# A new order of every engine's instructions in a four-unit graph network kernel

**Profile.** How to read it: one execution, slowest core, us unless ns; L and a number is a source line. 1 busy time by engine, 2 the same in 40 slices (tenths; PEclk the granted TensorE clock), 3 DMA queues, 4 the chain that set the end, 5 groups by cost and what they waited for, 6 DMA issues and landing times.

```text
span 135.4 us, 3062 instructions; the slowest of 8 cores (134.7 to 135.4 us)
## 1 busy us (share of the span) xinstructions
PE 128.9 (95%) x1072; PEld 127.2 (94%) x1072; DVE 99.9 (74%) x337; ACT 91.7 (68%) x242; POOL 51.2 (38%) x69
## 2 busy tenths in 40 slices
PE   6989999999999999999999999999999999999950
PEld 6979999999999999999999999999999999999950
DVE  0369999598997779777999798075895989613682
ACT  3666989877797867989876674444699696645100
POOL 1000014987431478659395414941220263710000
PEclk9999999999999999999999999999999999999995
DMA  3999910000000310000000000000000000000022
GB/s 113 155 322 236 310 52 5 0 5 0 0 1 5 48 30 0 5 2 2 0 0 5 2 0 0 5 0 0 0 7 0 0 0 0 5 0 0 5 77 77
DMA packets 3423, 4.99 MB, mean 37 GB/s; under 512 B 592, under 2 KB 1744, under 8 KB 3408
## 3 DMA queue, kind: packets, MB, share of 16 engines
q1 hardware_dynamic: 3408, 4.79, 13.8%
HBM read 4.26 MB, written 0.53 MB: 35 GB/s over the span
## 4 chain that ended last, share of the span: by engine, by line
PE 86%; DMA 5%; DVE 4%; ACT 1%; SPq 1%; issue 1%; DVEq 0%; ACTq 0%
PE bank L571 10%; PE bank L564 10%; PE bank L565 10%; PE bank L548 7%; PE bank L543 7%; PE bank L544 7%; PE bank L538 6%; PE bank L627 5%; PE bank L743 5%; DMA At_f<-adjT 5%; PE bank L663 3%; PE bank L664 3%; DVE x_nat L1040 2%; PE bank L731 2%; PE bank L732 1%; PE bank L733 1%
## 5 line engine op out<-in xcount | busy, mean ns | idle before, releaser
L1126 POOL TENSOR_TENSOR t_lo<-hT,t_hi 128x256 fp32r<-128x256 f32 x16 | 11.7, 741 | 34.0 <-ACT t_hi L795 34.0
L1130 POOL TENSOR_TENSOR rstd<-rstd,neg_half 128x2 f32<-128x2 f32 x12 | 8.5, 708 | 21.6 <-DVE rstd L1034 21.5
L564 PE MATMUL bank<-adjT_hi,n_hi 128*128 128x256 f32 x64 | 16.4, 282 | 0.0
L565 PE MATMUL bank<-adjT_lo,n_hi 128*128 128x256 f32 x64 | 16.2, 279 | 0.0
L961 DVE TENSOR_TENSOR n_lo<-bank,n_hi 128x256 fp32r<-128x256 f32 x24 | 9.9, 419 | 6.9 <-ACT n_hi L795 6.7
L795 ACT ACTIVATE n_hi<-bank 128x256 fp32r<-128x256 f32 x24 | 9.2, 383 | 5.1 <-PE bank L664 2.8
L571 PE MATMUL bank<-adjT_hi,n_lo 128*128 128x256 f32 x64 | 12.1, 282 | 0.0
L565 PEld LDWEIGHTS bank<-adjT_lo,n_hi 128*128 128x128 f32 x64 | 12.1, 189 | 0.0
L564 PEld LDWEIGHTS bank<-adjT_hi,n_hi 128*128 128x128 f32 x64 | 12.1, 189 | 0.0
L543 PE MATMUL bank<-m_hi,w_hi 128*128 128x256 f32 x40 | 12.0, 303 | 0.0
L961 DVE TENSOR_TENSOR q_lo<-bank,q_hi 128x256 fp32r<-128x256 f32 x24 | 10.1, 421 | 1.8 <-ACT q_hi L795 1.1
(11 more groups left out here) (168 smaller groups left out, 478.8 us busy)
## 6 DMA issues: line engine op xcount, KB each, us to landing
At_f<-adjT SPq DMA_DIRECT2D x4, 256.0 KB, 6.5
A_f<-adj SPq DMA_DIRECT2D x1, 1024.0 KB, 10.1
late_raw<-late_w SPq DMA_DIRECT2D x1, 576.0 KB, 11.1
x_in<-x SPq DMA_DIRECT2D x2, 256.0 KB, 4.0
out<-x_nat SPq DMA_DIRECT2D x4, 128.0 KB, 1.7
w_raw<-w_w SPq DMA_DIRECT2D x1, 256.0 KB, 7.6
dinv_row<-dinv_scratch SPq DMA_DIRECT2D x1, 256.0 KB, 4.6
u_raw<-u_w SPq DMA_DIRECT2D x1, 128.0 KB, 6.6
```

The costliest lines, as they stand in the source:

```text
L564: pe.matmul(b1, n_hi[k][:, c, :], mat_hi[:, c, own], start=start and c == 0, stop=False)
L565: pe.matmul(b1, n_hi[k][:, c, :], mat_lo[:, c, own], start=False, stop=False)
L1126: pool.tensor_tensor(t_lo[k][:, own], hT[u][:], t_hi[k][:, own].bitcast(F32), ALU.subtract)\
```

**Timings so far.**

| | before |
|---|---|
| median of 3 runs | 137.96 us (137.12 to 139.85) |
| the profiled execution's own time | 137.18 us |
| its span, slowest core (all: 134.7 to 135.4) | 135.4 us |
| TensorE matmul busy | 128.9 us, 95% |
| TensorE weight load busy | 127.2 us, 94% |
| VectorE busy | 99.9 us, 74% |
| ScalarE busy | 91.7 us, 68% |
| GpSimd busy | 51.2 us, 38% |
| granted TensorE clock, by core | 0.990 to 1.000 |

**Task.**

```python
def step(h, _):                                   # layer 0, five steps
    m_in = jnp.einsum('nm,bmd->bnd', adj, h)      # in and out matrix are both adj
    av = jnp.concatenate([m_in, m_in], axis=-1)
    u3 = h @ u3_w.T + u3_b
    z = jax.nn.sigmoid(av @ w3_w.T + w3_b + u3)
    r = jax.nn.sigmoid(av @ w4_w.T + w4_b + u3)
    hv = jnp.tanh(av @ w5_w.T + w5_b + (r * h @ u5_w.T + u5_b))
    return ((1.0 - z) * h + z * hv, None)
# layer 1: xs = [X, adj hops 1 and 2, twice]; relu(concat(xs) @ Theta1 + bias)
# layer 2: A = exp(8 tanh(Q K^T / sqrt(D) / 8)) * adj, rows divided by their sum; A @ x @ v
# layer 3: Chebyshev of order 3 on L = -(dinv A dinv): x W0 + Lx W1 + (2 L(Lx) - x) W2 + bias
x = _layernorm(x + _L0_gnn_ref(x, adj, adj, ...))
x = _layernorm(x + _L1_gnn_ref(x, adj, adj, ...))
x = _layernorm(x + _L2_gnn_ref(x, adj, ...))
x = _layernorm(x + _L3_gnn_ref(x, adj, ...))
```

**Patch.** All of the starts are planned anew; the planner now lets a ready GpSimd operation begin ahead of a VectorE operation that still waits. Nothing in the functions is touched: the diff changes the planner's durations (for matmul passes, turns and the last norm) and the two tables of starts, and with them the order of instructions on TensorE, ScalarE, VectorE and GpSimd. The operations, their waits and their tiles stay. Of the tables the last products and the last norm are shown (the numbers after a stage are the starts of u0 to u3); the others change in the same manner.

```diff
-PASS, TURN = 120, 165
+PASS, TURN = 117, 218
...
-    "BN": [("norm stats", "dve", 420, "norm_steps", "bank1"),
-           ("norm moments", "dve", 150, "norm_steps", "norm_steps"),
-           ("norm std", "act", 70, "norm_steps", "norm_steps"),
+    "BN": [("norm stats", "dve", 390, "norm_steps", "bank1"),
+           ("norm moments", "dve", 210, "norm_steps", "norm_steps"),
+           ("norm std", "act", 180, "norm_steps", "norm_steps"),
            ("norm recip", "dve", 70, "rstd", "norm_steps"),
-           ("norm normed", "dve", 540, "normed", "rstd")],
+           ("norm normed", "dve", 640, "normed", "rstd")],
...
-    "B hi0": {31: (123709, 128437, 127033, 124189)}, "B hi1": {31: (122785, 129157, 126553, 125389)},
-    "B lo0": {31: (124669, 128917, 127513, 124909)}, "B lo1": {31: (125149, 129637, 127753, 125869)},
-    "B seed": {31: (117687, 123510, 123246, 120683)}, "B x": {31: (120549, 127993, 126109, 123265)},
+    "B hi0": {31: (124240, 127984, 127048, 125176)}, "B hi1": {31: (123772, 128686, 126580, 125644)},
+    "B lo0": {31: (124708, 128452, 127516, 126112)}, "B lo1": {31: (124942, 129154, 127750, 126346)},
+    "B seed": {31: (117854, 119468, 121052, 120260)}, "B x": {31: (120648, 120204, 123328, 121988)},
...
-    "norm stats" 32: (125585, 130073, 128279, 126305), "norm moments" 32: (126132, 130620, 128826, 126852),
-    "norm std" 32: (126410, 130898, 129104, 127130), "norm recip" 32: (126725, 131120, 129326, 127542),
-    "norm normed" 32: (127002, 131317, 129523, 127739)
+    "norm stats" 32: (125372, 129584, 128180, 126776), "norm moments" 32: (125889, 130101, 128697, 127806),
+    "norm std" 32: (126227, 130439, 129035, 128144), "norm recip" 32: (126559, 130951, 129974, 128570),
+    "norm normed" 32: (127166, 131148, 130311, 128907)
```

More of the change, by code:

```diff
@@ L218 @@
 PLAN = {
[71 rows of a table removed]
-    "norm moments": {20: (70743, 74332, 81613, 80754), 24: (89122, 88775, 95476, 98067), 28: (105875, 109901,
-    113772, 115201), 32: (126132, 130620, 128826, 126852),}, "norm n_hi": {20: (72943, 76412, 83818, 82626), 28:
-    (107747, 112299, 116272, 117380),}, "norm n_lo": {20: (73420, 76889, 84295, 84995), 28: (110074, 112776, 117202,
-    117902),}, "norm normed": {20: (72303, 75772, 83178, 81986), 24: (91474, 90007, 96708, 99951), 28: (107107,
-    111659, 115548, 116740), 32: (127002, 131317, 129523, 127739),}, "norm recip": {32: (126725, 131120, 129326,
@@ L295 @@
-    127542),}, "norm rstd": {20: (71453, 75042, 82448, 81256), 24: (90744, 89277, 95978, 98808), 28: (106377,
-    110909, 114787, 116010),}, "norm stats": {20: (70231, 73612, 81101, 79978), 24: (88390, 88005, 94964, 97555),
-    28: (105363, 109389, 113260, 114689), 32: (125585, 130073, 128279, 126305),}, "norm std": {32: (126410, 130898,
-    129104, 127130),}, "norm summed": {20: (69769, 73150, 80419, 79516), 24: (87670, 87335, 94502, 96158), 28:
-    (104388, 108622, 112493, 113922),}, "norm var_eps": {20: (71228, 74817, 81890, 81031), 24: (90519, 89052, 95753,
@@ L300 @@
-    98583), 28: (106152, 110684, 114562, 115478),},
[71 rows of a table added]
+    "norm moments": {20: (70143, 73971, 81514, 79828), 24: (88034, 87372, 95074, 97665), 28: (105636, 109359,
+    113400, 115411), 32: (125889, 130101, 128697, 127806),}, "norm n_hi": {20: (72646, 75925, 83386, 84491), 28:
+    (107508, 111231, 116525, 117283),}, "norm n_lo": {20: (73123, 76402, 83863, 84968), 28: (107985, 111708, 117105,
+    117805),}, "norm normed": {20: (71703, 75203, 82746, 83258), 24: (90094, 90990, 96306, 99189), 28: (106868,
@@ new lines @@
+    110591, 114899, 116643), 32: (127166, 131148, 130311, 128907),}, "norm recip": {32: (126559, 130951, 129974,
+    128570),}, "norm rstd": {20: (70853, 74473, 82016, 80822), 24: (88593, 89263, 95576, 98459), 28: (106138,
+    109861, 113902, 115913),}, "norm stats": {20: (69631, 73220, 81002, 79316), 24: (87522, 86652, 94562, 97153),
+    28: (105124, 108847, 112888, 114514), 32: (125372, 129584, 128180, 126776),}, "norm std": {32: (126227, 130439,
+    129035, 128144),}, "norm summed": {20: (69169, 72550, 80262, 78854), 24: (87037, 86190, 94100, 95756), 28:
@@ L301 @@
+    (104357, 108080, 112121, 113747),}, "norm var_eps": {20: (70628, 74248, 81791, 80597), 24: (88368, 88298, 95351,
+    98234), 28: (105913, 109636, 113677, 115688),},
 }
 SHARED_PLAN = {
-    "adj hi": (21962, 22635, 25469, 30361), "adj lo": (22832, 24972, 27112, 31051), "adjT hi": (5200, 8100, 9200,
-    10200), "adjT lo": (5872, 8772, 10042, 10872), "biases": (13907,), "degree": (27872, 29142, 33873, 36022),
-    "diagonal": (24312, 26452, 30070, 32531), "dinv": (38776,), "dinv row": (38876,), "keep warm": (4630, 6962),
@@ L306 @@
-    "lap diagonal": (53552, 55898, 62703, 77589), "lap hi": (58606, 62491, 80519, 108054), "lap lo": (69223, 85695,
-    87085, 108744), "lap rows": (48876, 51126, 56538, 67673), "lap scaled": (56135, 61241, 68985, 100206),
[4 rows of a table removed]
+    "adj hi": (21837, 22664, 27969, 29240), "adj lo": (22527, 24647, 28893, 31033), "adjT hi": (5200, 8100, 9200,
+    10248), "adjT lo": (5872, 8772, 9872, 10920), "biases": (12655,), "degree": (28493, 30796, 33406, 35096),
+    "diagonal": (26067, 28233, 30373, 34376), "dinv": (40327,), "dinv row": (40427,), "keep warm": (4736, 6956),
@@ L312 @@
+    "lap diagonal": (54987, 55687, 60941, 68991), "lap hi": (62595, 71768, 80672, 93305), "lap lo": (77102, 85668,
+    87058, 93995), "lap rows": (50427, 52037, 56327, 63081), "lap scaled": (56139, 70832, 79909, 85689), "negative":
[4 rows of a table added]
 }
```

**After the run.** The edit hardly moved the run time (-0.37%).

| | before | after |
|---|---|---|
| median of 22 runs each | 137.19 us | 136.76 us |
| ratio | | 0.9963 (95% interval 0.9948 to 0.9979) |
| the profiled execution's own time | 137.18 us | 136.69 us |
| its span, slowest core (all) | 135.4 us (134.7 to 135.4) | 135.0 us (133.9 to 135.0) |
| TensorE matmul busy | 128.9 us | 128.1 us |

The changed kernel is faster by 0.37%, 0.5 us (0.0037 x 137.19), clear of the measurement's uncertainty and far from 2%. The medians are of all 22 runs; the ratio leaves out the slow ones (after: 154.53, 154.2 and 139.18 us), so it is not the quotient of the medians.

What follows compares the result with a forecast made beforehand. TensorE was taken to bound the kernel. Tail +0.2 us and small holes -0.5 to +0.5 us, with the old kernel at 137.18 us profiled and 137.96 us median, gave 137.5 us, between 136.2 and 139.2; within 2%: 0.84.

Steps and rivals of the forecast that it cites:

- TensorE has nearly no hole that an order could close: Body, 20 to 120 us: TensorE is always busy, 528 matmuls in 60 us at 114 ns apiece, so reordering wins nearly nothing.
- The front hangs on the arrival of adjT: Front of the kernel: it waits for adjT to arrive at 8.6 us, which no order moves.
- Tail: 2.85 us in place of 2.6, +0.2 us: From TensorE's last matmul to VectorE's last normalisation: 2.85 us in the new order instead of 2.6, so +0.2 us.
- the term for VectorE's work: Last norm: durations 0.48 + 0.25 + 0.17 + 0.73 = 1.6 us a unit against TensorE's 1.4, so VectorE sets the end.
- Unit 0's square root is waited for in full: Last norm: the new plan waits in full for unit 0's square root, counted against its gains; no separate size given.
- A freer order sends TensorE to operands that come late, 140.9 us: Rival: ScalarE or VectorE delivers operands late, some 0.6 us at each of five steps, 140.9 us; slower by over 2%: 0.08.
- The base: Starting time of the old kernel: profiled execution 137.18 us, median 137.96 us; 137.5 us was taken as likeliest.

**Why the prediction was right on TensorE and wrong on the tail.**

The measured outcome is 0.5 us less (ratio 0.9963, 0.9948 to 0.9979), and its main cause is the order of the last norm on VectorE, which brings VectorE's end 0.38 us nearer to TensorE's last matmul (2.27 us behind it in place of 2.65, on all eight cores). With that order alone put into the old kernel the ratio was 0.9972 (0.9949 to 0.9994), 0.4 us. With the old order put back into the changed kernel the ratio to the old kernel was 1.0044 (1.0014 to 1.0073). The prediction gave 137.5 us, between 136.2 and 139.2; the measured 136.76 us lies inside. That range would have held an effect of this size in either direction, so it says nothing for the tail, where the forecast had the wrong sign.

- **"TensorE has nearly no hole that an order could close": held.** Between 20 and 80 us it has 515 matmuls before and 518 after on core 0, 117 and 116 ns apiece, and is busy throughout. (The prediction's 528 and 114 ns add up six rows of 10 us, in which a matmul across a border counts twice.) A new order of the body (all stages before the last products), with the old tail, measured 0.9968 (0.9939 to 0.9996) in one run and 0.9989 (0.9965 to 1.0012) in another, 0.3 us in the mean; beside the second the changed kernel itself measured 0.9964 (0.9944 to 0.9984). So the body gives little, and by the times it isn't settled whether it gives anything. The Trainium skill, "Perfetto Trace Analysis", section "Identifying the Most-Contended Engine", warns that matmul busy time is no good measure of how near the peak a kernel is, as pipelined matmuls look smaller in the trace, and sends the reader to the share of the peak FLOPs and to the weight loads. The weight loads agree here, at 59.6 of 60 us before and 59.3 after in that stretch of the same core.
- **"The front hangs on the arrival of adjT": held in part.** In the kernel before, the chain that ended last goes back to that landing on three cores, the slowest among them, to that of `x` on three, and to none on two. The second chunk of adjT lands at 7.55 to 8.59 us on the eight cores before and at 7.05 to 8.93 after, with no change to its transfer. The mean landing was 8.24 us before and 7.83 after, and TensorE ended at 130.23 and 129.78 us. So from landing to TensorE's end it is 121.99 us before and 121.95 after, and the 0.45 us by which TensorE ended earlier in that one pair of traces is in the main the luck of the landings. The other traces bear this out: 122.0 and 122.1 us in the two with the old body, 121.9, 122.2, 121.9 and 122.0 in the four with the new one. A gain of the body doesn't show there. Beginning the first cast of adjT up to 0.9 us earlier, alone, measured 1.0001 (0.9973 to 1.0029).
- **"Tail: 2.85 us in place of 2.6, +0.2 us": this step failed.** VectorE ends 2.27 us behind the last matmul where it was 2.65, so -0.38 us. The move that brings it was named (unit 2's scaling goes into unit 1's wait for its square root), but the term for VectorE's work was mis-sized. The prediction counted 1.6 us a unit, more than the 1.4 us in which TensorE finishes one, and took VectorE to set the end. That sum adds recorded durations, and those of operations that don't depend on each other overlap. After, the statistics of 0.50 us are followed 0.41 us later by the next operation, the reciprocal of 0.15 us after 0.12, the aggregate of 0.25 us after 0.16, the scaling of 0.70 us after 0.62. That makes 1.31 us a unit, less than TensorE's 1.41, and so TensorE sets the pace: the statistics of units 0, 3, 2 and 1 each begin 0.04 to 0.05 us behind the unit's last matmul. Unit 0's square root is waited for in full (0.42 us), as the prediction said, and this delays nothing.

  From unit 1's statistics to the end the recorded durations give 0.48 + 0.17 + 0.25 + 0.73 + 0.17 + 0.73 = 2.53 us, where 2.23 were measured (132.84 - 130.61). The other 0.3 us of the forecast 2.85 would be VectorE's backlog ahead of those statistics, and there was none: they began 0.04 us behind the last matmul. In starts the sum is: statistics 0.49 us earlier (0.04 in place of 0.53 us behind the last matmul), less 0.11 us for unit 2's scaling inside unit 1's chain (2.23 in place of 2.12 us), -0.38 us.
- **What the prediction hadn't seen: the two halves of the new tail belong together.** It noted that the seeds and x products go ahead of the last mixes. That makes TensorE finish the units in even steps: units 0, 3 and 2 come 4.24, 2.83 and 1.41 us before unit 1, where it was 4.43, 3.72 and 1.86. With the old norm order such even steps are harmful: unit 0's reciprocal stands behind unit 3's statistics, which come 0.9 us later (counted back from the last matmul), and the delay runs through to the end; that tail is 3.51 us. With the new norm order both spacings give 2.27 us. The moved products thus bring nothing in the tail; the order of the norm does.
- **"A freer order sends TensorE to operands that come late, 140.9 us": did not happen**; between 20 and 120 us TensorE is busy for 99.9 us after and 100.0 before.
- **The base.** 137.5 us was set between the profiled execution's 137.18 us and a median of three, 137.96 us; over 22 runs the old kernel is at 137.19 us. The 0.8 us between the two medians are more than the whole effect.

The new order of GpSimd takes 3.6 us off GpSimd's waits for its rstd operands. That it is worth nothing in time is argued from TensorE's full stretches and from the tail, where GpSimd does nothing; GpSimd's order wasn't tried alone.

On the overlap of VectorE's operations: the Trainium skill, "VectorE: DVE Perf Modes", section "The DRAIN you can't avoid", says that the next operation does not start until the pipe has emptied, and adds that one that is not held starts earlier. Its first half, read with recorded durations, would bear out the prediction's sum, 2.53 us; the trace shows 2.23, with starts before the recorded end of the operation in front. The same skill's "Perfetto Trace Analysis", section "Optimizing Scalar/DVE Operations", says that the write acknowledgement is in the profiled duration and overlaps with the next instruction. The trace agrees with this one: 0.08 to 0.09 us of overlap behind the statistics and the scaling.

**What to carry to other kernels.**

Where one engine is full from end to end, look for what a new order can win at its two ends first; here the tail gave 0.4 us, and a new order of everything before it some 0.3 us by the times and none that the traces show. Find the last unit's chain behind that engine's last instruction, and let the previous unit's remaining work fill the last unit's waits instead of standing ahead of its first operation. Size such a chain from start to start of neighbouring operations, independent ones apart from dependent ones, not from the sum of their recorded durations; here that was the difference between +0.2 and -0.4 us. Change the finishing times of the units and the order that consumes them together, for here the old order of the norm on the new finishing times cost 1.1 us.

**What the runs showed of the hardware.**

- Independent VectorE operations follow each other sooner than their recorded durations say: statistics 0.41 us for 0.50, scaling 0.62 for 0.70, the same to 0.02 us on every core. Where the next operation needs the result of the one in front it starts behind the recorded end: 0.52 us for statistics of 0.48, 0.20 for a reciprocal of 0.17. From the end of one unit's aggregate over the square root on ScalarE (0.30 us) to the reciprocal, VectorE stands 0.42 us.
- The tail is far steadier than the front: 0.02 us of spread over eight cores, against 1.9 us for the landing of one and the same 256 KB transfer (7.05 to 8.93 us). A difference of 0.4 us is safe in the tail of one trace and not to be read from TensorE's end, which moved by 0.30 us in the mean of the cores (130.23 to 129.93) when nothing ahead of it was changed.
